# Cross-attention block: another order of loads, V products and low parts at the start of layer one

**Profile.** One profiled execution on the slowest core, in us unless ns is written; L12 is line 12 of the kernel. 1 busy time (PEld: TensorE's weight loads), 2 busy tenths in 40 slices (PEclk: granted clock), 3 DMA queues, 4 the chain that ended last, 5 costly groups with the idle time before them and its releaser, 6 DMA issues.

```text
span 269.3 us, 5522 instructions; the slowest of 8 cores (259.7 to 269.3 us)
## 1 busy us (share of the span) xinstructions
PE 240.1 (89%) x1994; PEld 195.3 (73%) x1994; DVE 154.1 (57%) x349; ACT 143.6 (53%) x486; POOL 126.9 (47%) x140
## 2 busy tenths in 40 slices
PE   1489749899999998998899999999989998899994
PEld 1457527687888876875788888897859987677763
DVE  2562472965555797552455555555193339699863
ACT  1335614476666562345755555555344457676760
POOL 2066063478883688410943365333362793873000
PEclk9858985999999999999999999999997999999999
DMA  6759955333332000300010000000000000000000
GB/s 84 214 131 249 279 176 170 97 101 85 88 88 86 0 2 0 101 9 2 2 39 0 2 0 2 1 2 0 2 15 1 2 0 0 2 2 12 4 16 24
DMA packets 11146, 14.11 MB, mean 52 GB/s; under 512 B 1008, under 2 KB 7920, under 8 KB 11120
## 3 DMA queue, kind: packets, MB, share of 16 engines
q1 hardware_dynamic: 11120, 13.76, 19.2%
HBM read 13.43 MB, written 0.33 MB: 51 GB/s over the span
## 4 chain that ended last, share of the span: by engine, by line
PE 58%; DVE 15%; ACT 8%; DMA 7%; issue 5%; SPq 3%; POOL 2%; DVEq 0%; POOLq 0%
PE pA L656 12%; PE pY L656 10%; PE pB L656 10%; PE pS L656 9%; PE pT_ L733 5%; PE pO L656 5%; ACT prob L523 5%; DMA staging<-in_k_rest 4%; DVE nmx L1081 3%; DMA staging<-in_k 3%; DVE prob L1043 1%; PE pY L965 1%; PE pT_ L965 1%; DVE kT L1075 1%; DVE nmx L1196 1%
## 5 line engine op out<-in xcount | busy, mean ns | idle before, releaser
L523 ACT ACTIVATE prob<-pS,nmx 128x128 f32<-128x128 f32 x160 | 56.2, 378 | 31.3 <-DVE nmx L1081 31.3
L386 POOL TENSOR_TENSOR prob<-prob,rden 128x512 f32<-128x512 f32 x40 | 40.8, 1039 | 59.7 <-DVE rden L1090 59.4
L1081 DVE TENSOR_REDUCE nmx<-pS 128x4 f32<-128x512 f32 x40 | 25.7, 684 | 31.6 <-PE pS L656 31.6
L523 ACT ACTIVATION_READ_ACCUMULATOR prob<-pS,nmx 128x1 f32 x160 | 34.7, 217 | 0.0
L514 ACT ACTIVATE pT<-pT_ 128x512 f32<-128x512 f32 x29 | 17.6, 608 | 26.7 <-PE pT_ L733 26.6
L733 PE MATMUL pT_<-ident,prob 128*128 128x128 f32 x160 | 24.7, 277 | 2.3 <-POOL prob L386 1.3
L656 PE MATMUL pS<-kT,qT 64*128 64x128 f32 x320 | 23.2, 284 | 3.3 <-ACT prob L523 3.0
L656 PEld LDWEIGHTS pS<-kT,qT 64*128 64x128 f32 x320 | 19.5, 187 | 7.6 <-issue 7.1
L733 PEld LDWEIGHTS pT_<-ident,prob 128*128 128x128 f32 x160 | 19.1, 142 | 7.3 <-issue 3.4
L1075 DVE COPY kT<-pB 128x512 f32<-128x512 f32 x20 | 13.8, 688 | 18.3 <-PE pB L656 18.3
L656 PE MATMUL pO<-pT,V 128*64 128x128 f32 x320 | 21.9, 279 | 0.7 <-ACT pT L514 0.7
(11 more groups left out here) (242 smaller groups left out, 569.7 us busy)
## 6 DMA issues: line engine op xcount, KB each, us to landing
staging<-in_k SPq DMA_DIRECT2D x5, 320.0 KB, 9.2
staging<-in_v SPq DMA_DIRECT2D x4, 320.0 KB, 3.1
staging<-in_q SPq DMA_DIRECT2D x3, 320.0 KB, 2.8
strA<-in_wo SPq DMA_DIRECT2D x1, 800.0 KB, 13.5
strB<-in_wo SPq DMA_DIRECT2D x1, 800.0 KB, 4.9
staging<-in_q_rest SPq DMA_DIRECT2D x3, 240.0 KB, 3.1
row<-in_rows SPq DMA_DIRECT2D x1, 640.0 KB, 7.0
staging<-in_w SPq DMA_DIRECT2D x2, 320.0 KB, 2.8
```

What stands on the lines that cost most here:

```text
L386: pool.tensor_tensor(v, v, rden[:, u % 2, hh, :].unsqueeze(2).broadcast_to([P, B, N]), ALU.mult).then_inc(norm_done, 1)
L523: last = nc.scalar.activation(prob[:, u % 2, hh, b * N:(b + 1) * N], pS[hh][:, b * N:(b + 1) * N], ACT.Exp, bias=nmx[:, u % 2, hh, b:b + 1 ...
L1081: nc.vector.tensor_reduce(nmx[:, u % 2, hh, :], pS[hh][:, :].rearrange("p (b n) -> p b n", b=B), AX.X, ALU.max, negate=True).then_inc(m_do ...
```

**Old kernel.**

- time, median of 3 runs: 269.05 us (268.89 to 290.91)
- profiled execution, its own time: 271.37 us
- its span on the slowest core (core 2): 269.3 us, granted clock 0.962
- spans of the other cores: 259.7 to 264.8 us, clock 0.979 to 0.994
- TensorE busy: 240.1 us (89%)
- VectorE, ScalarE, GpSimd busy: 154.1, 143.6, 126.9 us
- DMA, of 16 engines: 19.2% of the span, 13.76 MB in the main queue

**Computes.**

```python
n = layer_norm(x, ln1_g, ln1_b)
q, k, v = n @ a1_wq, n @ a1_wk, n @ a1_wv            # 160 -> 1280, 20 heads of 64
x = x + softmax(q @ k.T * 64 ** -0.5) @ v @ a1_wo + a1_bo
n = layer_norm(x, ln2_g, ln2_b)
x = x + attention(n, context, a2_wq, a2_wk, a2_wv, a2_wo, a2_bo)
```

**Modification.** SyncE loads x and then, once its first half is in, 12 weight chunks, context, 6 more chunks (all of layer one's), wo1, the rows of constants, and the rest; mask, spread, b1 and kv_w1 come after chunk 26. ident and the first norm's rows are issued by ScalarE. The V products of a layer stand one pair at a time behind the scores of the steps in V_LATE. GpSimd's low parts start once the first norm is scaled, and VectorE makes two low parts before the norm's own instead of four. The first norm is scaled, extended and transposed one batch row at a time, with the extension on ScalarE. Context is transposed in step 3, not 1, and 30 warm-up transposes stand in place of 18.

```diff
...
 LAG_T, LAG_O = 3, 4
 STEPS = PAIRS + LAG_O
 UNITS = 2 * PAIRS
-CTX_AT = 1
+CTX_AT = 3
 K_AHEAD = 2
-V_STEP = {(0, 3): 1, (0, 9): 2, (1, 10): 2}
+V_LATE = {(0, 1): (0, 0), (0, 2): (0, 1), (0, 4): (1, 0), (0, 5): (1, 1), (0, 7): (2, 0), (0, 8): (2, 1), (1, 8): (2, 0), (1, 9): (2, 1)}
 FILL_AT = STEPS - 2
 
 KV_AT = {PAIRS + 2: 0, PAIRS + 3: 1}
 
-WARM_UP = 18
+WARM_UP = 30
 
 
 LAG1_T, LAG1_V = 2, 4
...
 
 CHUNKS = weight_chunks()
 EARLY = 12
-DVE_EARLY = 4
+LAYER_1 = 18
+CONST_AT = 26
+DVE_EARLY = 2
 DVE_LOWS = range(14, 16)
 POOL_FIRST = 14
 CHUNKS_A_STEP = 2
...
 
 def bank_tiles(projection, own):
 
-    tiles = [(projection, 0, 0)] + [("v", 0, 0, j) for j in range(2)]
+    tiles = [(projection, 0, 0)]
     for a in range(2):
         for s in range(STEPS):
-            if (a, s) in V_STEP:
-                tiles += [("v", a, V_STEP[a, s], j) for j in range(2)]
             if s < PAIRS and (a, s) != (0, 0) and (projection == "q" or a == 0 or s >= K_AHEAD):
                 tiles.append((projection, a, s))
             if projection == "k" and a == 0 and PAIRS <= s < PAIRS + K_AHEAD:
                 tiles.append(("k", 1, s - PAIRS))
+            if (a, s) in V_LATE:
+                tiles.append(("v", a, *V_LATE[a, s]))
         if a == 0:
             tiles += [("v", 1, c, j) for c in range(2) for j in range(2)]
     tiles += [("kv", b) for b in range(0 if projection == "q" else 1, B, 2)]
...
             for i in range(2):
                 sp_eng.dma_start(xc[:, 2 * i:2 * i + 2, :],
                                  x_d[2 * i:2 * i + 2].rearrange("b p c -> p b c")).then_inc(x_in[i], 16)
-            sp_eng.dma_start(ident[:, :], ident_d).then_inc(ident_in, 16)
-            sp_eng.dma_start(row[:, 0:2, :], rows[0:2].unsqueeze(0).broadcast_to([P, 2, C])).then_inc(ln1_in, 16)
-            for i in range(4):
-                load(i)
-            for i in range(4, EARLY):
+            sp_eng.wait_ge(x_in[0], 16)
+            for i in range(EARLY):
                 load(i)
             sp_eng.dma_start(ctx_raw, ctx_d.rearrange("b p d -> p b d")).then_inc(ctx_in, 16)
-            sp_eng.dma_start(row[:, 2:10, :], rows[2:10].unsqueeze(0).broadcast_to([P, 8, C])).then_inc(const_in, 16)
-            sp_eng.dma_start(mask[:, :], mask_d).then_inc(const_in, 16)
-            sp_eng.dma_start(spread[:, :, :], spread_d).then_inc(const_in, 16)
-            sp_eng.dma_start(b1c[:, :], b1_cols).then_inc(const_in, 16)
+            for i in range(EARLY, LAYER_1):
+                load(i)
             sp_eng.dma_start(wo[0][:, :, :], wo1.rearrange("(t p) n -> p t n", p=P)).then_inc(wA_in, 16)
-            sp_eng.dma_start(kv_w1[:, :], l1_kv[1]).then_inc(kv1_in, 16)
-            for i in range(EARLY, len(CHUNKS)):
+            sp_eng.dma_start(row[:, 2:10, :], rows[2:10].unsqueeze(0).broadcast_to([P, 8, C])).then_inc(rows_in, 16)
+            for i in range(LAYER_1, len(CHUNKS)):
                 load(i)
+                if i == CONST_AT:
+                    sp_eng.dma_start(mask[:, :], mask_d).then_inc(const_in, 16)
+                    sp_eng.dma_start(spread[:, :, :], spread_d).then_inc(const_in, 16)
+                    sp_eng.dma_start(b1c[:, :], b1_cols).then_inc(const_in, 16)
+                    sp_eng.dma_start(kv_w1[:, :], l1_kv[1]).then_inc(kv1_in, 16)
                 if CHUNKS[i][0] == "k2" and i + 1 < len(CHUNKS) and CHUNKS[i + 1][0] == "v2":
                     sp_eng.dma_start(wo[1][:, :, :], wo2.rearrange("(t p) n -> p t n", p=P)).then_inc(wB_in, 16)
             sp_eng.wait_ge(y_full, 1)
...
                     pool.memset(c[:, kc, :, z0:z1], 0.0).then_inc(cm_ready, 1)
 
             root(0)
+            pool.wait_ge(scaled, B)
             for i in range(DVE_EARLY, POOL_FIRST):
                 low(i)
             later = [i for i in range(POOL_FIRST, len(CHUNKS)) if i not in DVE_LOWS]
...
                 nc.scalar.activation(kv_raw[b][:, C:2 * C], bank[:, C:2 * C],
                                      ACT.Copy).then_inc((a_done, b_done)[b % 2], 1)
 
-            for i in range(6):
+            nc.scalar.dma_start(ident[:, :], ident_d).then_inc(ident_in, 16)
+            nc.scalar.dma_start(row[:, 0:2, :], rows[0:2].unsqueeze(0).broadcast_to([P, 2, C])).then_inc(ln1_in, 16)
+            for i in range(4):
                 high(i)
             act.wait_ge(pool_const, 3)
+            for b in range(B):
+                act.wait_ge(scaled, b + 1)
+                nc.scalar.activation(n_ext[:, b, C:C + 2 * CR].rearrange("p (s c) -> p s c", s=2),
+                                     n_ext[:, b, P:C].unsqueeze(1).broadcast_to([P, 2, CR]), ACT.Copy).then_inc(ext_ready, 1)
             norm_halves(0)
-            for i in range(6, 8):
+            for i in range(4, 6):
                 high(i)
             q_copy(0, 0)
-            for i in range(8, 10):
+            for i in range(6, 10):
                 high(i)
-            v_copy_a(0, 0, 0)
-            for i in range(10, EARLY):
-                high(i)
-            v_copy_a(0, 0, 1)
             for a in range(2):
                 if a == 1:
                     for c, j in ((0, 0), (0, 1), (1, 0), (1, 1)):
...
                 for s in range(STEPS):
                     if s < PAIRS and (a, s) != (0, 0):
                         q_copy(a, s)
+                    if (a, s) == (0, 1):
+                        for i in range(10, EARLY):
+                            high(i)
                     if a == 0 and s == CTX_AT:
                         for kc in range(KC):
                             act.wait_ge(cT_full, kc + 1)
...
             def norm_transposes(k):
                 n, b0, b1 = PARTS[k]
                 main, rest = norm_banks[k]
-                pe.wait_ge(ext_ready, k + 1)
                 for b in range(b0, b1):
+                    pe.wait_ge(scaled, B * n + b + 1)
                     last = nc.tensor.transpose(main[:, b * N:(b + 1) * N], n_ext[:, b, 0:P], ident[:, :])
                 last.then_inc(nT_full, 1)
                 for b in range(b0, b1):
+                    pe.wait_ge(ext_ready, B * n + b + 1)
                     last = nc.tensor.transpose(rest[0:3 * CR, b * N:(b + 1) * N], n_ext[:, b, P:P + 3 * CR], ident[:, :])
                 last.then_inc(nT_full, 1)
 
...
             norm_transposes(0)
             keys(0, 0, norm=0)
             into_a(A_AT["q", 0, 0], "q1", slice(0, P))
-            for j in range(2):
-                values_b(0, 0, j)
-                values_a(0, 0, j)
             for a in range(2):
                 if a == 1:
                     for c, j in ((0, 1), (1, 0), (1, 1)):
...
                                 last = nc.tensor.transpose(pY[kc][:, b * N:(b + 1) * N], ctx_raw[:, b, kc * P:(kc + 1) * P],
                                                            ident[:, :])
                             last.then_inc(cT_full, 1)
-                    if (a, s) in V_STEP:
-                        for j in range(2):
-                            values_a(a, V_STEP[a, s], j)
-                            values_b(a, V_STEP[a, s], j)
                     if s < PAIRS and (a, s) != (0, 0):
                         into_a(A_AT["q", a, s], f"q{a + 1}", slice(s * P, (s + 1) * P), norm=1 if (a, s) == (1, 0) else None)
                     if LAG_T <= s < PAIRS + LAG_T:
...
                         scores(a, s - 1)
                     if a == 1 and s + 1 in KV_AT:
                         keys_values(KV_AT[s + 1], 0)
+                    if (a, s) in V_LATE:
+                        values_a(a, *V_LATE[a, s])
+                        values_b(a, *V_LATE[a, s])
                     if LAG_T <= s < PAIRS + LAG_T:
                         weigh(a, s - LAG_T)
                     if (a, s) == (0, FILL_AT):
...
                 dve.wait_ge(rstd_ready, k + 1)
                 for b in range(b0, b1):
                     dve.wait_ge(centred, B * n + b + 1)
-                    last = nc.vector.scalar_tensor_tensor(out=n_ext[:, b, 0:C], in0=n_ext[:, b, 0:C], scalar=rstd[:, 1, b:b + 1],
-                                                          in1=row[:, 2 * n + 1, :], op0=ALU.mult, op1=ALU.add)
-                last.then_inc(scaled, 1)
-                dve.wait_ge(scaled, k + 1)
-                nc.vector.tensor_copy(n_ext[:, b0:b1, C:C + 2 * CR].rearrange("p b (s c) -> p b s c", s=2),
-                                      n_ext[:, b0:b1, P:C].unsqueeze(2).broadcast_to([P, b1 - b0, 2, CR])).then_inc(ext_ready, 1)
+                    nc.vector.scalar_tensor_tensor(out=n_ext[:, b, 0:C], in0=n_ext[:, b, 0:C], scalar=rstd[:, 1, b:b + 1],
+                                                   in1=row[:, 2 * n + 1, :], op0=ALU.mult, op1=ALU.add).then_inc(scaled, 1)
+                if n > 0:
+                    for b in range(b0, b1):
+                        dve.wait_ge(scaled, B * n + b + 1)
+                    nc.vector.tensor_copy(n_ext[:, b0:b1, C:C + 2 * CR].rearrange("p b (s c) -> p b s c", s=2),
```

(24 more changed lines are left out.)

**Forecast.** TensorE was taken to set the time from about 20 us on, with waits before that and near 35 us. Gains of 10.6 us less about 2 us coming back gave 269 - 8.6, or 260.5 us, range 255.5 to 265.5.

**After the run.** The edit saved 2.6% of the run time.

The changed kernel took 262.13 us (median of 4 runs, 261.12 to 262.87) against 268.97 us before; the ratio is 0.9742, with a 95% interval of 0.9691 to 0.9793. That is 6.8 us, or 2.6%. One of the four runs of before took 290.91 us, with the cores of a die disturbed; the comparison leaves it out.

The account below looks back on a forecast made before the run.

Parts of the forecast that it names:

- The stall behind a chunk of layer one's key weights and the low clock after it: Ahead of a V product: the 3.6 us wait goes, plus 2 of 2.9 us lost at low clock in 40 to 50 us.
- The start: Ahead of the first norm's transposes: saves 2 of 3.7 us waiting and 2 of 4.0 us lost at low clock.
- V's products in place of the wait for the exponentials: At the second scores: V's products fill TensorE's 1.7 us wait, of which 1 us is counted as gain.
- What comes back: About 2 us lost: weights issued after x, GpSimd waiting for rows behind wo1, layer two's last V leaving its thin end steps.
- The way to the other side: Stall only moves as GpSimd frees staging slots later, start's low clock stays: 3 to 4 us won, 265.5 us; no own chance.

**Why the prediction was right, and where its terms were off.**

The main cause of the 6.8 us is the order of the loads. With the order put back alone the kernel took 270.1 us instead of 262.1, no faster than the 269.0 us before; with the new order alone in the old kernel it took 263.6 us, 5.2 us under before. All the rest of the change brought 1.4 us more, within overlapping intervals: the earlier start gained and GpSimd's wait for a late load cost. The forecast was 260.5 us with a range of 255.5 to 265.5, faster by over 2% at 0.76; 262.1 us lies in it and 1.6 us above the point. Point by point:

- **The stall behind a chunk of layer one's key weights and the low clock after it: 5.6 us were counted.** In the old kernel, VectorE stood before this chunk, which took 11.93 us to land behind context, constants and wo1, and TensorE waited 0 to 3.8 us by core for a key copy behind it. The new order alone brought 5.2 us in time and 4.4 us in the median core. Mechanism and size were right. The slowest core, on which the metric rests, was also the one with one of the longest stalls (3.6 us) and the lowest clock.
- **The start: 4 us were counted, half for an earlier norm and half for a better clock.** With ident, rows, low parts, extension and warm-up back as before, 2.5 us were lost. The term was sized 1.5 us too large and a part of its reason was wrong. The prediction let the constants' other queue bring the norm forward, but VectorE's first centring started at a median of 8.1 us both before and after: the first norm's rows came earlier, and x's second half later (the last of the four statistics started at 6.9 to 8.2 us, where before it was 3.9 to 5.2). It also had GpSimd's low parts stand before the norm; in the old kernel GpSimd was done with the norm's root and idle for 7.08 us before its first low part (core 2). They met VectorE's instead: on the same core a low part of 128 x 256 took VectorE 0.42 us alone and 1.53 us while GpSimd made one of its own. What the traces show is this. With the start put back the first product with a weight came at a median of 13.6 us instead of 12.3, behind VectorE's and ScalarE's parts of weights, which stand ahead of the norm's parts. From there to the first scores the cores took 6.5 to 10.3 us: on all eight, 6 to 16 passes came about 0.2 us later each at the low clock, and four waited for the norm's low part. In the changed kernel five cores took 5.5 to 5.6 us without a slow pass, and the three with 6 to 15 slow ones took 6.4 to 8.3 us. Whether the longer warm-up or the shorter idle time behind it did that was not taken apart.
- **V's products in place of the wait for the exponentials: 1 us was counted.** The 1.7 us wait did vanish. Yet with V put back alone the kernel was 1.3 us faster, not slower, within overlapping intervals. With GpSimd's wait out of the way on both sides, V's new place was worth 3.9 us (258.5 against 262.4 us), or 2.9 us in the median core.
- **What comes back: 2 us were counted, for late weights, for GpSimd's wait and for layer two's V products.** GpSimd makes the sum of x and the output bias in its program order and waits there for the rows of constants, which now come behind wo1. This wait was named, but it was the term most under-sized: with that one instruction moved later the kernel took 258.5 us, so the wait alone costs 3.6 us. That is 1.6 us more than all that was to come back, as much as the forecast missed by. It ate what V's new place brings, since the earlier exponentials are what GpSimd would have worked on. Layer two took 0.4 us longer (86.0 against 85.6 us in the median core). That its last V products now stand ahead of the thin steps was argued as the cause, not shown: with V put back alone it took 85.2 to 85.7 us, but the old kernel with the new loads, whose V was never moved, took 85.6 to 86.9 us. What it costs to issue the weights only once x is in was not measured by itself.
- **The way to the other side.** The strongest rival was that the stall only moves, because GpSimd frees the staging slots later, for 265.5 us. Little of it came. In the changed kernel SyncE waited for slots between the last loads of layer one, and on four cores VectorE waited 0.4 to 1.8 us for the key chunk; on core 4, the slowest, it cast it at 26.29 us without a wait. The stall did move in another form, to GpSimd's wait for the rows.

That the point came within 1.6 us is in part luck. The terms do not simply add: put back one at a time, the three parts cost 8.0, 2.5 and -1.3 us, which is 9.2 and not 6.8 us, and a load order worth more than was counted (8.0 against 5.6 us) made up for a start and a V worth less. The load order is worth 8.0 us in the new kernel and 5.2 us in the old one, because whoever comes to a late chunk earlier only waits longer for it: TensorE's stall in the new kernel with the old order was 7.3 to 10.6 us. The context transposes' new place and the norm's work batch row by batch row were put back in no run.

**What to carry to other kernels.**

When engines take their work in order, put the loads in the order in which the first engine in program order stands before them, and look at every engine: a small operand of an off-path step (here a sum that is needed more than 60 us later) can hold up all that stands behind it. A stall that waits for data caps what any earlier speed-up can bring, so take away the data wait first and judge the others after it. On eight cores read the spread as well as the median, since a part that helps the median core by little can move the slowest one by more, or the other way.

**What was not expected of the hardware.**

**A second queue did not make the first transfers sooner as a whole.** With ident and the first norm's rows issued by ScalarE at 0.74 and 1.20 us, ident let TensorE start at 3.10 us instead of 5.45, but the second half of x took 6.73 us from issue to landing on core 4, where before it took 2.5 us on core 2. The chain of the changed kernel there:

```profile
1.24 6.73 DMA xc<-in_x
7.97 0.02 issue
7.99 0.55 DVE stat L1031 x2
```

Before, and with the start put back, all four statistics had started by 5.2 us on every core. The Trainium skill, DMA: Bandwidth & Descriptors, section "Issuing engines are not separate DMA queues", says that transfers of different issuing engines run on the same 16 DMA engines and interleave, and that issuing from several saves only the time of the issue. The trace agrees on the interleaving: what ident and the rows won, x lost. For a single transfer the second queue did more than save the issue: ident was issued 1.00 us earlier and landed 2.35 us earlier. Two things changed there at once, the queue and the weights' wait for x's first half. The wait made the weights come later (the first was issued at 3.46 us instead of 2.71), which by itself leaves more room for x, so the queue is the likelier cause; no run shows it alone.

**The clock followed the stalls.** In 25 to 50 us the granted clock of the eight cores was 0.73 to 0.86 with the old load order in the changed kernel, whose TensorE idles 7.3 to 10.6 us there, and 0.97 to 1.00 in the changed kernel with GpSimd's sum moved later. 2.4 GHz is the full level and 1.2 GHz the half one, and the first products behind the 9.3 us stall (core 6) ran at the half level: a V pass that takes 0.40 us at full clock took 0.63 us. The granted clock there was 0.56, by estimate 3.5 us of full-speed work lost in 8 us:

```profile
34.00:42.00 8.00, 6.99 (x24) 5.64 (x24) 3.57 (x8) 4.37 (x20) 5.11 (x5) 0.56 0.69 208
```

**The granted clock of the profile can miss a slow stretch.** In four of the eight cores with the start put back it reads 1.00 from 12 to 25 us, while 6 to 16 passes there took 0.6 us or more; on the cores that read 0.50 they take 0.63 us. The length of a known product is the better witness.
